# A recommendation tower on one core: late layers a quarter later and split, projection in f16 with its low part taken by TensorE

## The chip, the cores and the metric

The kernel runs on one core of a Trainium2 chip. The metric is the device time of the whole program in microseconds (us). All else here is one profiled execution and three timed runs of the kernel before.

## The reference

For each of 2048 samples, 26 embedding rows of 64 numbers are gathered from 26 tables, projected to 128 numbers and normalised, mixed by a 32x26 matrix and normalised again; a dense vector of 256 is projected and normalised too. All pairs of the 33 rows are multiplied, the 528 products go through a linear layer with a layer norm, and a three-layer perceptron gives one number.

```python
x = layer_norm(dense_t @ Wd.T, gd, bd)
y = layer_norm(einsum('bnd,ed->bne', sparse_t, Ws), gs, bs)
y = layer_norm(einsum('bne,pn->bep', y, Wsi), gsi, bsi)
T = concatenate([x[:, None, :], swapaxes(y, 1, 2)], axis=1)
Z = einsum('bnd,bmd->bnm', T, T)
z = layer_norm(Z[:, TRIL_I, TRIL_J] @ Wl.T, gl, bl) * mask
h = relu(concatenate([z, dense_t]) @ W_top1 + b_top1)
y = relu(h @ W_top2 + b_top2) @ W_top3
```

## The kernel before

The samples go in 16 tiles of 128, each tile in 4 quarters, so there are 64 quarters. A tile's embeddings are 13 chunks (k) of 128 rows by two halves; the quarters take 4, 3, 3 and 3 chunks. Each engine runs a loop over q (STEPS), in an order written out by hand, and semaphores tie the engines together. An engine executes its list strictly in order, so an instruction that waits holds up all that stands behind it.

GpSimd does nothing but gather (L277): 26 indirect DMAs a tile, each of 128 rows, into one of two buffers `emb`. Before the gathers of a quarter it waits until emb_n of the same quarter two tiles back was made (L272).

TensorE, in step q (L443 to L471): `turn` (L306) waits for the quarter's gathers and transposes its chunks into turn_bank, in quarter 1 with the product for x (L295) ahead. ScalarE copies them to emb_t (L505). `g_product` (L318) multiplies them by gram_w; in quarter 2 it also transposes x_n (L329). VectorE multiplies that by the embeddings (L702) and sums it (L705) to the variances; ScalarE takes the root (L480), VectorE the reciprocal (L716) and makes emb_n (L719). `project(q-1)` (L343) makes y_banks from the folded rows of the quarter before; it waits for ScalarE's copy `folded` (L573) and for `tt` (L694). ScalarE squares y (L546), VectorE sums (L728), root and reciprocal follow, and VectorE writes tt in the next step. `gram(q-2)` (L354) makes the pairwise products of 32 samples: 64 small matmuls and 8 more, in f32. ScalarE and VectorE bring them to gram_s (L513, L515, L733). SyncE sends them to HBM and back, regrouped, as `pairs` (L246, L250). `fold(q)` (L332) waits for emb_n and mixes it into fold_bank.

The late layers run once a tile, at fixed lags in quarters behind the tile's first. At lag 7 (quarter 3): ScalarE makes pairs_hi (L535), VectorE pairs_lo (L713), TensorE `interact` (L368, 15 f16 products of 512 columns) into tower_bank, ScalarE the sum of squares (L576) and root. At lag 8 (quarter 0): z_n (L531), `turn_z` (L377) before gram, z_hi (L541), z_lo (L724), and the first half of `hidden1` (L383, 30 f16 products). At lag 9 (quarter 1): its other half, and four relus (L554). At lag 10 (quarter 2): `hidden2` (L397, 16 f32 instructions), two relus (L564), and `last_layer` (L405) behind the fold. At lag 11 (quarter 3): ScalarE's copy of y (L526), for which the next tile's interact waits. tower_bank serves all of these in turn. They stand before the fold, but behind it in quarter 0 and in the last quarter (`folds_first`, L461). An f32 operand shows as two instructions per product.

Of the kernel before, what the change touches and what calls it, by code (L numbers as in the profile page):

```python
# [7 lines left out]
ALU = mybir.AluOpType  # L8
# [43 lines left out]
LAG_INTERACT, LAG_TURN, LAG_HIDDEN1, LAG_HIDDEN2, LAG_OUT = 7, 8, 9, 10, 11  # L52
# [41 lines left out]
PACK_A, PACK_A_W = pack_layout(("ws", E), ("gs", E), ("bs", E), ("ident", P), ("marks", 4), ("gd", 1), ("bd", 1))  # L94
# [5 lines left out]
def build_tower(nc, table, first, ids, pack_a, pack_b, pack_c, dense_t, wl, w1, w2, out):  # L100
    with ExitStack() as ctx:
# [23 lines left out]
        identity, marks = a_sb[:, PACK_A["ident"]], a_sb[:, PACK_A["marks"]]  # L125
        gd_sb, bd_sb = a_sb[:, PACK_A["gd"]], a_sb[:, PACK_A["bd"]]
# [13 lines left out]
        wg_sb = sb("wg_sb", [P, E])  # L140
        bs_hi, bs_lo = sb("bs_hi", [P, E], F16), sb("bs_lo", [P, E], F16)
        wsum_hi, wsum_lo = sb("wsum_hi", [P, PR], F16), sb("wsum_lo", [P, PR], F16)
        bs_rows = sb("bs_rows", [P, E], F16)
# [22 lines left out]
        folded = sb("folded", [P, BS * PR])  # L166
# [33 lines left out]
        fold_done, fold_out = sem("fold_done"), sem("fold_out")  # L200
# [81 lines left out]
        def _(pe):  # L282
# [59 lines left out]

            def project(q):  # L343
                pe.wait_ge(fold_out, q + 1)
                await_(pe, norm_done, q)
                terms = [(bs_rows, wsum_rows[:].rearrange("p s q -> p (s q)")), (wg_sb, folded[:])]
# [21 lines left out]
            def interact(i):  # L368
                await_(pe, yv_out, i)
                pe.wait_ge(pairs_out, i + 1)  # L370
                for k in range(RK):
# [3 lines left out]
                mm.then_inc(z_done, 1)  # L375
# [21 lines left out]
            def hidden2(i):  # L397
                pe.wait_ge(h1_out, i + 1)
                for m in range(KH2):
# [3 lines left out]
                mm.then_inc(h2_done, 1)  # L403
# [22 lines left out]
            def late_layers(q):  # L426
                if (i := late_tile(q, LAG_INTERACT)) is not None:
                    if i == 0:
                        pe.wait_ge(s_w1_ready, 1)
                        pe.wait_ge(parts, 1)  # L430
                    interact(i)
                if (i := late_tile(q, LAG_TURN)) is not None:
                    if i == 0:
                        pe.wait_ge(parts, 2)
                    hidden1(i, (0, 1))
                if (i := late_tile(q, LAG_HIDDEN1)) is not None:
                    hidden1(i, (2, 3))
                if (i := late_tile(q, LAG_HIDDEN2)) is not None:
                    if i == 0:
                        pe.wait_ge(s_w2, 16)  # L440
                    hidden2(i)

            for q in range(STEPS):  # L443
                m = q % NQ
                if q < QUARTERS:
                    turn(q)
                    g_product(q)
                if 1 <= q <= QUARTERS:
                    if q == 1:
                        pe.wait_ge(s_bias, 1)  # L450
                    project(q - 1)
# [378 lines left out]
```

## Time and profile before

| | us |
|---|---|
| device time, median of 3 runs (lowest, highest) | 596.15 (593.15, 600.22) |
| device time of the profiled execution | 600.01 |
| its span, first to last instruction | 598.1 |
| TensorE, GpSimd, VectorE, ScalarE busy | 490.2, 414.0, 396.8, 281.1 |
| mean granted TensorE clock | 0.983 |

The page gives the busy time of each engine. The list of waits says who was idle for whom, the timeline gives start and length of each group of instructions, the windows the busy time and the DMA traffic of a stretch. A start differs from the end of the instruction before it by less than a duration, since instructions overlap in their pipelines: how long a block takes is read from the starts of the blocks.

### The profile page before, as it was taken

Reading aid. Unit: us, or ns where it says so; the run is one execution under the profiler, and the core shown is the slowest. Engines: PE = TensorE matmul, PEld = TensorE weight load, DVE = VectorE, ACT = ScalarE, POOL = GpSimd, SP = SyncE. Lnnn points to the kernel's source line nnn. Section 1 sums busy time; section 2 is a strip of 40 time slices with the busy share of each in tenths; the row PEclk is TensorE's granted clock in tenths of the full one; section 3 lists DMA queues with packets and bytes.
Section 4 is the critical chain, followed back from the end, with each engine's and each line's share of the span. In section 5 each row is a group of like instructions: output and inputs, shape, how many; then the busy total and the mean of one; then the engine's idle time right before and its main releaser. Section 6 shows DMA issues by size and latency. Waiting matters only on the chain.

```text
span 598.1 us, 18580 instructions
## 1 busy us (share of the span) xinstructions
PE 490.2 (82%) x7815; PEld 368.8 (62%) x7815; DVE 396.8 (66%) x671; ACT 281.1 (47%) x743; POOL 414.0 (69%) x420
## 2 busy tenths in 40 slices
PE   0577678888899888888889888888888898889766
PEld 0445456757676666667576766667576766667535
DVE  2778886767668576767677675766676785767610
ACT  1224544545554554545455554545455545545421
POOL 5777877777777777777777777777777777773000
PEclk9989889999999999999999999999999999999987
DMA  8112222222222222222222222222222222222100
GB/s 307 22 23 47 40 47 53 51 58 51 57 45 57 45 59 46 50 52 51 59 47 58 43 56 50 53 46 56 52 52 56 46 59 46 49 45 41 21 17 1
DMA packets 64981, 31.57 MB, mean 53 GB/s; under 512 B 45058, under 2 KB 57603, under 8 KB 64644
## 3 DMA queue, kind: packets, MB, share of 16 engines
q0 software_dynamic: 13312, 13.66, 12.2%
q1 hardware_dynamic: 51156, 13.73, 10.7%
q10 hardware_dynamic: 432, 3.01, 1.3%
q8 instruction: 62, 1.02, 0.7%
q14 instruction: 19, 0.16, 0.1%
HBM read 25.10 MB, written 5.25 MB: 51 GB/s over the span
## 4 chain that ended last, share of the span: by engine, by line
PE 70%; ACT 16%; DVE 9%; issue 3%; DMA 2%; SPq 0%; ACTq 0%
PE y_banks L350 11%; PE prod_bank L327 10%; PE tower_bank L392 9%; PE tower_bank L373 9%; PE fold_bank L338 9%; PE gram_bank L361 7%; PE tower_bank L401 5%; ACT emb_t L505 5%; ACT folded L573 3%; ACT h_t L554 3%; PE turn_bank L315 2%; DMA ids_sb<-in_ids 2%; ACT std L480 2%; ACT junk_z L576 2%; PE tower_bank L408 1%
## 5 line engine op out<-in xcount | busy, mean ns | idle before, releaser
L277 POOL DMA_INDIRECT emb<-in_table,ids_sb x390 | 383.7, 984 | 118.9 <-issue 118.9
L480 ACT ACTIVATE std<-var,eps 128x32 f32<-128x32 f32 (+2 forms) x128 | 40.0, 312 | 164.4 <-DVE var L705 131.8
L327 PE MATMUL prod_bank<-gram_w,emb_t 128*128 128x128 f32 x416 | 64.9, 296 | 62.1 <-ACT emb_t L505 61.2
L327 PEld LDWEIGHTS prod_bank<-gram_w,emb_t 128*128 128x128 f32 x416 | 52.6, 195 | 77.5 <-ACT emb_t L505 77.5
L338 PE MATMUL fold_bank<-fold_w,emb_n 128*128 128x192 f32 (+4 forms) x512 | 85.0, 310 | 6.0 <-DVE emb_n L719 6.0
L702 DVE TENSOR_TENSOR prod<-prod_bank,emb 128x512 f32<-128x512 f32 (+1 forms) x64 | 37.8, 590 | 72.7 <-PE prod_bank L327 67.3
L338 PEld LDWEIGHTS fold_bank<-fold_w,emb_n 128*128 128x128 f32 x512 | 78.1, 193 | 9.6 <-DVE emb_n L719 3.8
L728 DVE TENSOR_REDUCE var<-square 128x32 f32<-128x1024 f32 x64 | 78.0, 1218 | 6.3 <-ACT square L546 2.3
L694 DVE TENSOR_TENSOR tt<-y_banks,rstd 128x1024 f32<-128x1024 f32 x64 | 78.3, 1224 | 2.1
L361 PEld LDWEIGHTS gram_bank<-tt 128*32 128x32 f32 x4096 | 48.4, 110 | 45.3 <-issue 42.1
L350 PE MATMUL y_banks<-folded,wg_sb 64*128 64x512 f32 x256 | 67.2, 604 | 0.0
L546 ACT ACTIVATE square<-y_banks 128x1024 f32<-128x1024 f32 x64 | 64.5, 1008 | 1.6 <-PE y_banks L350 1.6
L573 ACT ACTIVATE folded<-fold_bank 128x512 f32<-128x512 f32 x64 | 38.0, 594 | 49.4 <-PE fold_bank L338 49.3
L361 PE MATMUL gram_bank<-tt 128*32 128x34 f32 x4096 | 57.8, 201 | 2.7 <-DVE tt L694 1.7
L505 ACT ACTIVATE emb_t<-turn_bank 128x512 f32<-128x512 f32 (+1 forms) x64 | 33.1, 517 | 28.6 <-PE turn_bank L315 28.6
L733 DVE COPY_PREDICATED gram_s<-first_sb,gram_bank 128x128 f32<-128x128 int32 x64 | 44.5, 696 | 1.4 <-ACT gram_s L515 1.4
L719 DVE TENSOR_TENSOR emb_n<-emb,rstd 128x512 f32<-128x512 f32 (+1 forms) x64 | 37.9, 592 | 2.2
L705 DVE TENSOR_REDUCE var<-prod 128x8 f32<-128x512 f32 (+1 forms) x64 | 37.5, 586 | 2.2
L277 POOL DMA_INDIRECT emb<-in_table,first_sb x26 | 30.1, 1158 | 12.6 <-issue 7.6
L392 PE MATMUL tower_bank<-z_hi,w_hi 128*128 128x128 f16 x192 | 37.1, 226 | 1.6 <-DVE z_lo L724 1.6
L743 DVE RECIPROCAL rstd<-std 128x32 f32<-128x32 f32 x64 | 22.5, 352 | 22.9 <-ACT std L480 22.9
L392 PE MATMUL tower_bank<-z_lo,w_hi 128*128 128x128 f16 x192 | 37.0, 225 | 0.0
(129 smaller groups left out, 866.9 us busy)
## 6 DMA issues: line engine op xcount, KB each, us to landing
emb<-in_table,ids_sb POOLq DMA_INDIRECT x390
bounce<-gram_s SPq DMA_DIRECT2D x64, 80.0 KB
pairs<-bounce SPq DMA_DIRECT2D x256, 20.0 KB
dense_in<-in_dense_t SPq DMA_DIRECT2D x16, 128.0 KB
wl_sb<-in_wl ACTq DMA_DIRECT2D x1, 1280.0 KB, 7.4
w_sb<-in_w ACTq DMA_DIRECT2D x1, 1280.0 KB, 11.1
w_sb<-in_w SPq DMA_DIRECT2D x1, 512.0 KB, 11.3
emb<-in_table,first_sb POOLq DMA_INDIRECT x26
```

Of the source, the lines that this page charges most:

```text
L277: pool.indirect_dma_start(emb[i % 2][:, k, h, :], None, table[:, :], bass.IndirectOffsetOnAxis(ap=at, axis=0)).then_inc(gathered[i % 2][m] ...
L327: mm = pe.matmul(prod_bank[:, c * P:(c + 1) * P], emb_t[:, k, :], gram_w[:], start=True, stop=True)
L338: mm = pe.matmul(fold_bank[:, c * PR:(c + width) * PR], merged(emb_n[:, k:k + 1, :, :]), fold_w[:, k, s0:s0 + width, :].rearrange("p s q - ...
L350: mm = pe.matmul(y_banks[:, h * 512:(h + 1) * 512], w[rows, :], f[rows, :], start=(n == 0), stop=(n == len(terms) - 1))
L361: pe.matmul(gram_bank[u % 2][PR * j:PR * (j + 1), g * GC:g * GC + TC], t[:, b, 0:PR], t[:, b, :], start=True, stop=True)
L373: mm = pe.matmul(tower_bank[:], u[:, :, :, k].rearrange("p j g -> p (j g)"), w[:, k, :], start=(k == 0 and n == 0), stop=(k == QK and n == 2))
L392: mm = pe.matmul(tower_bank[:, m * P:(m + 1) * P], w[:, k, m * P:(m + 1) * P], u, start=(k == 0 and n == 0), stop=(k == KO + KD - 1 and n ...
L505: act.activation(emb_t[:, chunks_of(m), :].rearrange("p k r -> p (k r)"), turn_bank[:, 0:len(CG[m]) * P], ACT.Copy).then_inc(turned_out, 1)
L546: act.activation(square[:].rearrange("p s q -> p (s q)"), y_banks[:], ACT.Square).then_inc(sq_done, 1)
L573: act.activation(folded[:], fold_bank[:], ACT.Copy).then_inc(fold_out, 1)
L694: dve.tensor_tensor(tt[ti % 2][:, tm * QS:(tm + 1) * QS, 0:PR], y_banks[:].rearrange("p (s q) -> p s q", q=PR), rstd2[:].unsqueeze(2).broa ...
L728: dve.tensor_reduce(var2[:], square[:], AX.X, ALU.add).then_inc(var_done, 1)
```

## The change

The lags of all late layers but the split of the pairs grow by one quarter: pairs_hi and pairs_lo stay at lag 7, now late in the step, interact is at lag 8 (quarter 0), turn_z at 9 (quarter 1, now at the end of the step, behind the fold), hidden1 whole at 10 (quarter 2), hidden2 and the last layer at 11 (quarter 3), the copy of y at 12 (quarter 0, at the head of ScalarE's step). Each of interact, hidden1 and hidden2 is cut in two: a first part (3 of 15 products, 15 of 60, 8 of 16 instructions) stands between the turn and `g_product`, the rest stands behind gram and before the fold. In the last quarter both stand behind the fold.

The projection's f32 product is replaced by three f16 products, of high and low parts. ScalarE copies fold_bank to f16 (fold_hi, in the place of `folded`); TensorE adds minus the identity times fold_hi to fold_bank (`take_high`, in the next step behind the turn), and ScalarE copies what is left to f16 (fold_lo, behind emb_t). The weights are split once, in the setup, by three new VectorE operations, and the first pack grows by a 128x128 matrix. The orders of ScalarE and VectorE are rewritten to match.

```diff
-LAG_INTERACT, LAG_TURN, LAG_HIDDEN1, LAG_HIDDEN2, LAG_OUT = 7, 8, 9, 10, 11
+LAG_PAIRS, LAG_INTERACT, LAG_TURN, LAG_HIDDEN1, LAG_HIDDEN2, LAG_OUT = 7, 8, 9, 10, 11, 12
...
-PACK_A, PACK_A_W = pack_layout(("ws", E), ("gs", E), ("bs", E), ("ident", P), ("marks", 4), ("gd", 1), ("bd", 1))
+PACK_A, PACK_A_W = pack_layout(("ws", E), ("gs", E), ("bs", E), ("ident", P), ("minus", P), ("marks", 4), ("gd", 1), ("bd", 1))
...
-        folded = sb("folded", [P, BS * PR])
+        fold_hi, fold_lo = sb("fold_hi", [P, BS * PR], F16), sb("fold_lo", [P, BS * PR], F16)
...
@@ -340,10 +343,17 @@
                                    start=(n == 0), stop=(n == len(FOLDS[m]) - 1), skip_group_check=True)
                 mm.then_inc(fold_done, 1)
 
+            def take_high(q):
+
+                pe.wait_ge(fold_high, q + 1)
+                pe.matmul(fold_bank[:], minus[:], fold_hi[:], start=False, stop=True,
+                          skip_group_check=True).then_inc(fold_rest, 1)
+
             def project(q):
                 pe.wait_ge(fold_out, q + 1)
                 await_(pe, norm_done, q)
-                terms = [(bs_rows, wsum_rows[:].rearrange("p s q -> p (s q)")), (wg_sb, folded[:])]
+                terms = [(bs_rows, wsum_rows[:].rearrange("p s q -> p (s q)")), (wg_hi, fold_hi[:]),
+                         (wg_lo, fold_hi[:]), (wg_hi, fold_lo[:])]
                 for n, (w, f) in enumerate(terms):
                     for h in range(2):
...
-            def interact(i):
-                await_(pe, yv_out, i)
-                pe.wait_ge(pairs_out, i + 1)
-                for k in range(RK):
+            def interact(i, ks):
+                if ks[0] == 0:
+                    await_(pe, yv_out, i)
+                    pe.wait_ge(pairs_out, i + 1)
+                for k in ks:
                     for n, (u, w) in enumerate(((pairs_hi, wl_hi), (pairs_hi, wl_lo), (pairs_lo, wl_hi))):
                         mm = pe.matmul(tower_bank[:], u[:, :, :, k].rearrange("p j g -> p (j g)"), w[:, k, :],
                                        start=(k == 0 and n == 0), stop=(k == QK and n == 2))
-                mm.then_inc(z_done, 1)
+                if ks[-1] == QK:
+                    mm.then_inc(z_done, 1)
 
             def turn_z(i):
...
@@ -423,50 +437,61 @@
                                        start=(k == 0), stop=(k == KO - 1))
                 mm.then_inc(s_b1_ps, 1)
 
-            def late_layers(q):
+            def first_part(q):
                 if (i := late_tile(q, LAG_INTERACT)) is not None:
                     if i == 0:
                         pe.wait_ge(s_w1_ready, 1)
                         pe.wait_ge(parts, 1)
-                    interact(i)
-                if (i := late_tile(q, LAG_TURN)) is not None:
+                    interact(i, (0,))
+                if (i := late_tile(q, LAG_HIDDEN1)) is not None:
                     if i == 0:
                         pe.wait_ge(parts, 2)
-                    hidden1(i, (0, 1))
-                if (i := late_tile(q, LAG_HIDDEN1)) is not None:
-                    hidden1(i, (2, 3))
+                    hidden1(i, (0,))
                 if (i := late_tile(q, LAG_HIDDEN2)) is not None:
                     if i == 0:
                         pe.wait_ge(s_w2, 16)
-                    hidden2(i)
+                    hidden2(i, (0,))
+
+            def second_part(q):
+                if (i := late_tile(q, LAG_INTERACT)) is not None:
+                    interact(i, range(1, RK))
+                if (i := late_tile(q, LAG_HIDDEN1)) is not None:
+                    hidden1(i, range(1, KH1))
+                if (i := late_tile(q, LAG_HIDDEN2)) is not None:
+                    hidden2(i, (1,))
 
             for q in range(STEPS):
-                m = q % NQ
+                last = q == QUARTERS - 1
                 if q < QUARTERS:
                     turn(q)
-                    g_product(q)
                 if 1 <= q <= QUARTERS:
                     if q == 1:
                         pe.wait_ge(s_bias, 1)
+                    take_high(q - 1)
+
+                if not last:
+                    first_part(q)
+                if q < QUARTERS:
+                    g_product(q)
+                if 1 <= q <= QUARTERS:
                     project(q - 1)
-                if (i := late_tile(q, LAG_TURN)) is not None:
-                    turn_z(i)
                 if 2 <= q < QUARTERS + 2:
                     if q == 3:
                         pe.wait_ge(s_wl_ready, 1)
                     gram(q - 2)
                 if q == 1:
                     setup_products()
-
-                folds_first = m == 0 or q == QUARTERS - 1
-                if not folds_first:
-                    late_layers(q)
+                if not last:
+                    second_part(q)
                 if q < QUARTERS:
                     if q == 0:
                         pe.wait_ge(s_fold_ready, 1)
                     fold(q)
-                if folds_first:
-                    late_layers(q)
+                if last:
+                    first_part(q)
+                    second_part(q)
+                if (i := late_tile(q, LAG_TURN)) is not None:
+                    turn_z(i)
                 if (i := late_tile(q, LAG_HIDDEN2)) is not None:
                     last_layer(i)
...
@@ -517,65 +542,68 @@
 
             for q in range(STEPS):
                 i, m = divmod(q, NQ)
-                if q < QUARTERS:
-                    turn_out(q)
-                if m == 1 and i + 1 < TILES:
-                    x_root(i + 1)
                 if (t := late_tile(q, LAG_OUT)) is not None:
                     act.wait_ge(yv_done, t + 1)
                     act.activation(y_all[0:1, samples(t)].rearrange("o (g j) -> o j g", j=4),
                                    tower_bank[0:1, H2:H2 + P].rearrange("o (j g) -> o j g", j=4),
                                    ACT.Copy).then_inc(yv_out, 1)
+                if q < QUARTERS:
+                    turn_out(q)
+                if 1 <= q <= QUARTERS:
+                    act.wait_ge(fold_rest, q)
+                    act.activation(fold_lo[:], fold_bank[:], ACT.Copy).then_inc(fold_out, 1)
+                if m == 1 and i + 1 < TILES:
+                    x_root(i + 1)
                 if (t := late_tile(q, LAG_TURN)) is not None:
-                    act.wait_ge(z_rstd, t + 1)
-                    act.activation(z_n[:], tower_bank[:, 0:OU], ACT.Copy, scale=rstd3[:]).then_inc(z_scaled, 1)
-                if (t := late_tile(q, LAG_INTERACT)) is not None:
-                    act.wait_ge(regrouped[t % 2], 256 * (t // 2 + 1))
-                    await_(act, z_done, t)
-                    act.activation(pairs_hi[:], pairs[t % 2][:], ACT.Copy).then_inc(pairs_high, 1)
+                    act.wait_ge(z_done, t + 1)
+                    act.activation(junk_z[:], tower_bank[:], ACT.Square, accum_out=var3[:]).then_inc(z_sq, 1)
+                    act.wait_ge(z_sq, t + 1)
+                    sqrt(std3[:], var3[:], 1.0 / O, z_std, eps_z)
                 if q < QUARTERS:
                     act.wait_ge(var1_done, q + 1)
                     sqrt(std1[:, chunks_of(m), :], var1[:, chunks_of(m), :], 1.0, std1_done)
-                if (t := late_tile(q, LAG_TURN)) is not None:
-                    act.wait_ge(zt_done, t + 1)
-                    act.activation(z_hi[:].rearrange("p k b -> p (k b)"), tower_bank[:, 0:OU],
-                                   ACT.Copy).then_inc(zt_out, 1)
                 if 1 <= q <= QUARTERS:
                     act.wait_ge(y_done, q)
                     await_(act, var_done, q - 1)
                     act.activation(square[:].rearrange("p s q -> p (s q)"), y_banks[:], ACT.Square).then_inc(sq_done, 1)
+                if (t := late_tile(q, LAG_TURN)) is not None:
+                    act.wait_ge(z_rstd, t + 1)
+                    act.activation(z_n[:], tower_bank[:, 0:OU], ACT.Copy, scale=rstd3[:]).then_inc(z_scaled, 1)
                 if m == 1 and i + 1 < TILES:
                     x_scale(i + 1)
                 if 2 <= q < QUARTERS + 2:
                     gram_copy(q - 2)
+                if (t := late_tile(q, LAG_PAIRS)) is not None:
+                    act.wait_ge(regrouped[t % 2], 256 * (t // 2 + 1))
+                    await_(act, z_done, t)
+                    act.activation(pairs_hi[:], pairs[t % 2][:], ACT.Copy).then_inc(pairs_high, 1)
+                if m == 2 and i < TILES:
+                    act.wait_ge(dense_got[i % 2], 16 * (i // 2 + 1))
+                    act.activation(by_residue(dense_hi[:, :, samples(i)]), from_sample(dense_in[i % 2][:]),
+                                   ACT.Copy).then_inc(dense_high, 1)
+                if 1 <= q <= QUARTERS:
+                    act.wait_ge(var_done, q)
+                    sqrt(std2[:], var2[:], 1.0 / PR, std_done)
                 if (t := late_tile(q, LAG_HIDDEN1)) is not None:
                     act.wait_ge(h1_done, t + 1)
                     for n in range(KH1):
                         ins = act.activation(h1_t[:, n, :], tower_bank[:, n * P:(n + 1) * P], ACT.Relu,
                                              bias=b1_sb[:, n:n + 1], scale=1.0 / UP)
                     ins.then_inc(h1_out, 1)
-                if m == 2 and i < TILES:
-                    act.wait_ge(dense_got[i % 2], 16 * (i // 2 + 1))
-                    act.activation(by_residue(dense_hi[:, :, samples(i)]), from_sample(dense_in[i % 2][:]),
-                                   ACT.Copy).then_inc(dense_high, 1)
                 if (t := late_tile(q, LAG_HIDDEN2)) is not None:
                     act.wait_ge(h2_done, t + 1)
                     for n in range(KH2):
                         ins = act.activation(h2_t[:, n, :], tower_bank[:, n * P:(n + 1) * P], ACT.Relu,
                                              bias=b2_sb[:, n:n + 1])
                     ins.then_inc(h2_out, 1)
-                if 1 <= q <= QUARTERS:
-                    act.wait_ge(var_done, q)
-                    sqrt(std2[:], var2[:], 1.0 / PR, std_done)
                 if q < QUARTERS:
                     act.wait_ge(fold_done, q + 1)
                     await_(act, y_done, q)
-                    act.activation(folded[:], fold_bank[:], ACT.Copy).then_inc(fold_out, 1)
-                if (t := late_tile(q, LAG_INTERACT)) is not None:
-                    act.wait_ge(z_done, t + 1)
-                    act.activation(junk_z[:], tower_bank[:], ACT.Square, accum_out=var3[:]).then_inc(z_sq, 1)
-                    act.wait_ge(z_sq, t + 1)
-                    sqrt(std3[:], var3[:], 1.0 / O, z_std, eps_z)
+                    act.activation(fold_hi[:], fold_bank[:], ACT.Copy).then_inc(fold_high, 1)
+                if (t := late_tile(q, LAG_TURN)) is not None:
+                    act.wait_ge(zt_done, t + 1)
+                    act.activation(z_hi[:].rearrange("p k b -> p (k b)"), tower_bank[:, 0:OU],
+                                   ACT.Copy).then_inc(zt_out, 1)
                 if q == 2:
...
@@ -635,8 +663,11 @@
             x_inverse(0)
 
             dve.wait_ge(s_wsum_ps, 1)
+            dve.tensor_copy(wg_hi[:], wg_sb[:])
+            dve.tensor_copy(minus[:], minus_sb)
             dve.tensor_copy(bs_hi[:], bs_sb)
             link(dve.tensor_copy(wsum_hi[:], fold_bank[:, 0:PR]))
+            dve.tensor_tensor(wg_lo[:], wg_sb[:], wg_hi[:], ALU.subtract)
             dve.tensor_tensor(bs_lo[:], bs_sb, bs_hi[:], ALU.subtract)
             link(dve.tensor_tensor(wsum_lo[:], fold_bank[:, 0:PR], wsum_hi[:], ALU.subtract))
...
```

In VectorE's loop four pieces move: the reciprocal rstd3 from before the product (L702) to behind x_affine, z_lo from before the sum L728 to behind dense_lo, pairs_lo from before rstd1 to the end of the step (now at LAG_PAIRS), and the reciprocal rstd2 from behind dense_lo to before it.

## Rows read from the trace of the kernel before

**Rows 1.** The page, busy time of each engine over the span.
```profile
PE 490.2 (82%) x7815; PEld 368.8 (62%) x7815; DVE 396.8 (66%) x671; ACT 281.1 (47%) x743; POOL 414.0 (69%) x420
```

**Rows 2.** Waits: engine, line, releaser; us in total, times, longest.
```profile
POOL emb L277 <- issue: 126.5, 415, 0.3
...
PE prod_bank L327 <- ACT emb_t L505: 61.2, 63, 3.1
```

**Rows 3.** Timeline of GpSimd: start, us, line; idle before.
```profile
5.46 1.08 POOL L277 DMA_INDIRECT emb<-in_table,first_sb  x1 [5.02 <-DVE first_sb L610]
...
80.95 0.94 POOL L277 DMA_INDIRECT emb<-in_table,ids_sb  x1 [0.30 <-issue]
...
355.86 1.27 POOL L277 DMA_INDIRECT emb<-in_table,ids_sb  x1 [0.30 <-issue]
...
383.65 1.46 POOL L277 DMA_INDIRECT emb<-in_table,ids_sb  x1 [0.30 <-issue]
...
544.86 0.94 POOL L277 DMA_INDIRECT emb<-in_table,ids_sb  x1 [0.30 <-issue]
```

**Rows 4.** Timeline of TensorE, from one turn of quarter 0 to the next.
```profile
360.85 0.60 PE L315 MATMUL turn_bank<-a_sb,emb 128*128 128x128 f32 x4
363.08 1.16 PE L327 MATMUL prod_bank<-gram_w,emb_t 128*128 128x128 f32 x8 [1.64 <-ACT emb_t L505]
364.17 0.39 PE L350 MATMUL y_banks<-wsum_rows,bs_rows 64*128 64x512 f16 x2
364.40 1.02 PE L350 MATMUL y_banks<-folded,wg_sb 64*128 64x512 f32 x4
365.35 0.55 PE L380 MATMUL tower_bank<-a_sb,z_n 128*128 128x128 f32 x3
...
394.13 0.60 PE L315 MATMUL turn_bank<-a_sb,emb 128*128 128x128 f32 x4
```

**Rows 5.** Timeline of the end: TensorE, ScalarE and VectorE.
```profile
550.78 0.55 PE L315 MATMUL turn_bank<-a_sb,emb 128*128 128x128 f32 x3
...
555.51 1.41 PE L338 MATMUL fold_bank<-fold_w,emb_n 128*128 128x64 f32 x8 [0.74 <-DVE emb_n L719]
...
571.20 2.05 PE L401 MATMUL tower_bank<-h_t,w_sb 128*128 128x128 f32 x16 [1.23 <-ACT h_t L554]
...
574.60 0.39 ACT L526 ACTIVATE y_all<-tower_bank 1x128 f32<-1x128 f32 x1 [0.69 <-PE tower_bank L408]
...
575.55 0.82 DVE L713 TENSOR_TENSOR pairs_lo<-pairs,pairs_hi 128x640 f16<-128x640 f32 x1 [6.13 <-ACT pairs_hi L535]
...
576.52 0.38 PE L373 MATMUL tower_bank<-wl_hi,pairs_hi 128*128 128x512 f16 x1 [1.96 <-DVE pairs_lo L713]
```

**Rows 6.** Windows after the last gather; last columns: clock, DMA share, GB/s.
```profile
547.00:548.25 1.25, 1.25 (x40) 1.23 (x27) 1.09 (x3) 1.25 (x4) 0.00 (x0) 1.00 0.00 0
```

**Rows 7.** Timeline of VectorE beside the two long gathers.
```profile
355.49 0.82 DVE L713 TENSOR_TENSOR pairs_lo<-pairs,pairs_hi 128x640 f16<-128x640 f32 x1
...
383.66 0.68 DVE L739 TENSOR_TENSOR dense_lo<-dense_in,dense_hi 128x256 f16<-128x256 f32 x1
```

**Rows 8.** Chain that ended last (start, us), then groups by line and shape.
```profile
356.46 3.41 PE tower_bank L373 x15
...
368.40 1.67 PE tower_bank L392 x30
...
385.16 0.53 PE tower_bank L408 x4
...
L573 ACT ACTIVATE folded<-fold_bank 128x512 f32<-128x512 f32 x64 | 38.0, 594 | 49.4 <-PE fold_bank L338 49.3
...
L719 DVE TENSOR_TENSOR emb_n<-emb,rstd 128x384 f32<-128x384 f32 x48 | 26.8, 558 | 1.6
...
L724 DVE TENSOR_TENSOR z_lo<-tower_bank,z_hi 128x384 f16<-128x384 f32 x16 | 8.8, 550 | 3.6 <-ACT z_hi L541 3.6
L541 ACT ACTIVATE z_hi<-tower_bank 128x384 f16<-128x384 f32 x16 | 7.8, 490 | 1.3 <-PE tower_bank L380 1.3
```

More of the change, by code:

```diff
@@ L199, in build_tower @@
             sem(n) for n in ("var1_done", "std1_done", "rstd1_done", "emb_scaled"))
[L200 removed]
+        fold_done, fold_high, fold_rest, fold_out = (sem(n) for n in ("fold_done", "fold_high", "fold_rest", "fold_out"))
         y_done, sq_done, var_done, std_done, rstd_done, norm_done = (
@@ L395, in hidden1, with hidden2 @@
                     mm.then_inc(h1_done, 1)
-            def hidden2(i):
-                pe.wait_ge(h1_out, i + 1)
-                for m in range(KH2):
+            def hidden2(i, ms):
+                if ms[0] == 0:
+                    pe.wait_ge(h1_out, i + 1)
+                for m in ms:
                     for k in range(KH1):
@@ L696, in _ @@
                                       rstd2[:].unsqueeze(2).broadcast_to([P, QS, PR]), ALU.mult).then_inc(norm_done, 1)
-                if (t := late_tile(q, LAG_TURN)) is not None:
-                    dve.wait_ge(z_std, t + 1)
-                    dve.reciprocal(rstd3[:], std3[:]).then_inc(z_rstd, 1)
                 if q < QUARTERS:
@@ L710, in _ @@
                     x_affine(i + 1)
-                if (t := late_tile(q, LAG_INTERACT)) is not None:
-                    dve.wait_ge(pairs_high, t + 1)
-                    dve.tensor_tensor(pairs_lo[:], pairs[t % 2][:], pairs_hi[:], ALU.subtract).then_inc(pairs_out, 1)
+                if (t := late_tile(q, LAG_TURN)) is not None:
+                    dve.wait_ge(z_std, t + 1)
+                    dve.reciprocal(rstd3[:], std3[:]).then_inc(z_rstd, 1)
                 if q < QUARTERS:
@@ L721, in _ @@
                                       ALU.mult).then_inc(emb_scaled, 1)
-                if (t := late_tile(q, LAG_TURN)) is not None:
-                    dve.wait_ge(zt_out, t + 1)
-                    dve.tensor_tensor(z_lo[:].rearrange("p k b -> p (k b)"), tower_bank[:, 0:OU],
-                                      z_hi[:].rearrange("p k b -> p (k b)"), ALU.subtract).then_inc(z_parts, 1)
                 if 1 <= q <= QUARTERS:
@@ L736, in _ @@
                         src[:, :, SL:PR].rearrange("p g (k r) -> p g k r", r=4)).then_inc(gram_out, 1)
+                if 1 <= q <= QUARTERS:
+                    dve.wait_ge(std_done, q)
+                    dve.reciprocal(rstd2[:], std2[:]).then_inc(rstd_done, 1)
                 if m == 2 and i < TILES:
@@ L740, in _ @@
                                       by_residue(dense_hi[:, :, samples(i)]), ALU.subtract).then_inc(dense_split, 1)
-                if 1 <= q <= QUARTERS:
-                    dve.wait_ge(std_done, q)
-                    dve.reciprocal(rstd2[:], std2[:]).then_inc(rstd_done, 1)
+                if (t := late_tile(q, LAG_TURN)) is not None:
+                    dve.wait_ge(zt_out, t + 1)
+                    dve.tensor_tensor(z_lo[:].rearrange("p k b -> p (k b)"), tower_bank[:, 0:OU],
+                                      z_hi[:].rearrange("p k b -> p (k b)"), ALU.subtract).then_inc(z_parts, 1)
+                if (t := late_tile(q, LAG_PAIRS)) is not None:
+                    dve.wait_ge(pairs_high, t + 1)
+                    dve.tensor_tensor(pairs_lo[:], pairs[t % 2][:], pairs_hi[:], ALU.subtract).then_inc(pairs_out, 1)
                 if q == 0:
```

8 lines of the change are left out of this document (6 added, 2 removed).

## The prediction

> **What bounds the kernel now.** I read the busy shares first [rows 1]: TensorE 490.2 us of 598.1, GpSimd 414.0, so TensorE looks like the bound with GpSimd far behind. The list of waits [rows 2] corrects the second half. GpSimd has an idle gap before 415 of its 416 gathers, but each is 0.3 us of "issue", and not one of them is a wait for another engine's buffer. So GpSimd never pauses: it is a second serial stream, and its share of 69% hides that. Its timeline [rows 3] has gathers at a pace of 1.25 us (22 of them from 355.86 to 383.65, less 0.33 for the long first one, make 1.248 each). It runs from 5.46 to 545.80 us whatever the others do. 26 gathers a tile at 1.248 are 32.4 us; TensorE's tile, from one four-chunk turn to the next, is 33.3 us (360.85 to 394.13) [rows 4]. Two streams of nearly one length run side by side.
>
> How far apart are they? The gathers that the turn at 360.85 needs end with the one of 355.86, at 357.13: TensorE comes 3.7 us later, and this is the smallest distance I find from tile 2 on; at the last turn it is 550.78 - 545.80 = 5.0 us [rows 3, 5]. A gather's bytes arrive soon after its instruction: after the last gather (end 545.80) nothing moves from 547.00 to 548.25 [rows 6], so the data is there at most 1.2 us after the instruction's end. I take 1.4 with its signal, 3.7 as the upper bound. TensorE so has at most 2.3 us of lead to gain at the smallest distance, and 3.6 at the end. **Past that, a faster TensorE waits for gathers.**
>
> The gathers are not quite at a fixed pace: some take 1.27 or 1.46 us where most take 0.94 [rows 3]. Each long one overlaps a VectorE operation with both inputs in SBUF (pairs_lo at 355.49 for 0.82, dense_lo at 383.66 for 0.68), and ends just after the overlap could have ended [rows 7]. From the 53rd gather (80.95) to the end, 14 tiles take 464.9 us, 33.2 each: 0.8 a tile over the 32.4. The first two tiles have 10.6 us of such loss, mostly under the long setup operations.
>
> The Trainium skill (SBUF — State Buffer, Who interferes with whom) says that a VectorE instruction with two SBUF inputs contends with a GpSimd instruction that reads SBUF, but that a probe of tensor_tensor saw no stalled DMA. By the second statement the gathers would lose nothing and end 10.7 us sooner over these 14 tiles; the rows speak for the first. That other outcome is rival 1 below.
>
> **The projection.** Before: two f16 products (364.17 to 364.40, 0.23 us for both halves) and the f32 ones, 1.18 us together until 365.35 [rows 4]. After: four f16 pairs, 4 x 0.23 = 0.92. That saves 0.26 a quarter, 1.0 a tile. The new take_high is one 512-column f16 product: 15 such take 3.41 us [rows 8], so 0.23 each and 0.9 a tile. TensorE's work is unchanged to 0.1 us a tile. ScalarE gets one more copy of 128x512, 0.594 us [rows 8], in each quarter: 38 us in all, on an engine that is busy 281.1 of 598 [rows 1]. The three new VectorE operations and the wider first pack cost under 1 us in the setup; I take nothing, since the distance above is larger then.
>
> **The order.** What can gain is the wait of the products for ScalarE's copy of the turned rows: 61.2 us, 3.8 a tile [rows 2]; the one at 363.08 is 1.64. TensorE's tile without them is 33.3 - 3.8 = 29.5. New waits, walked by quarter with the durations of rows 4 and 8:
> - Quarter 0: between fold and products stand the last layer (0.53), the turn (0.45), take_high (0.23) and a fifth of the interaction (0.68), 1.9 together; ScalarE needs 0.7 for the high copy and 0.6 for the turned rows, 1.3. Wait 0.1.
> - Quarter 1: no late layer stands there. The x product, the turn and take_high are 1.1 against 1.6: 0.5. Behind the products only project and gram stand (2.0), while the fold needs emb_n (0.56, after a product, a sum, a root behind another root, and a reciprocal), 2.4 after them: 0.4.
> - Quarter 2: the hidden layer's first block needs z_lo, and so fold_hi, z_hi and z_lo in turn (0.6, 0.5, 0.55 with signals) after the fold, against turn_z and the turn (0.8): 1.2.
> - Quarter 3: take_high waits for the high copy, which stands behind the four relus: 0.3.
>
> Sum 2.5, so TensorE alone would do a tile in 32.0 us. Bounds: 30.9 if the waits of quarters 2 and 3 prove nothing, and 34.4 if the second copy were exposed in full in each quarter (4 x 0.6 on top). I take 32.0, since in my walk fold_lo ends 0.4 us or more before the project that needs it.
>
> **So the gathers set the pace.** 32.0 is below 32.4. The tile then costs 32.4 plus what the gathers lose to VectorE. Before, this loss was 0.8. The VectorE operations are the same ones, only their phase against the gathers moves. With a random phase an operation of duration d costs about (d - 0.13)^2 / (2 x 1.25), since a gather that starts inside it is held to its end less 0.13 (0.82 - 0.37 = 0.45 gives 0.33). For three emb_n of 0.56, one of 0.69, pairs_lo, dense_lo and z_lo that is 0.65 a tile. It depends on phases that I cannot work out to 0.2 us; bounds 0 and 1.4. With 0.65 the last gather ends 14 x (0.77 - 0.65) = 1.7 us earlier, at 544.1.
>
> **The tail.** The last turn comes 1.4 after that, at 545.5. From it to the last fold's end: 5.6 instead of 6.1 (555.51 + 1.4 - 550.78) [rows 5]. In the last quarter hidden2 of tile 13 and its last layer stand behind the fold, and ScalarE's relu stands ahead of the high copy: take_high at fold + 3.4, a fifth of the interaction of tile 14, project at + 4.65, gram of quarter 62, the rest of the interaction to + 9.2, tt at + 10.2, gram of the last quarter to + 11.0, turn_z at + 11.1, hidden1 whole (3.4) from + 13.0, relus, hidden2 (571.20 to 573.3 before), last layer, y at + 21.5, and then the interaction of tile 15. Before, that one started at 576.52, fold + 19.6: hidden1 was half done ahead, but pairs_lo (575.55) was late, behind y (574.60) [rows 5]. So 27.1 us from last turn to this start, instead of 25.7: the tail loses 1.4. The rest, 598.1 - 576.5 = 21.6, stays; half its products ran at the 1.2 GHz level, and another pattern there is worth 3 us either way.
>
> Sum: 544.1 + 1.4 + 27.1 + 21.6 = 594.2 us of span, 3.9 below 598.1: 1.7 from the gathers, 3.6 from the distance at the end, less 1.4 of tail. With the 1.9 us that lay outside the span (600.01 - 598.1) it is 596.1 for a profiled execution. The runs shown have their median at 596.15, 3.9 below that execution; I take the difference off the median: 592.3 us, 0.6% faster. A change of under 1% is about what this kernel's measurement cannot tell from none.
>
> **Rivals.**
> 1. The gathers lose almost nothing (0 to 0.2 a tile): 14 x 0.67 = 9.4 us earlier with 0.1, so 596.15 - 11.6 = 584.5. For it: several tiles in a row had only two long gathers, and a slip of 0.2 us moves an operation off one. Against: TensorE's 32.0 is then itself nearly the bound, and phases are as likely to hit. Chance 0.25.
> 2. ScalarE's second round (turn, high copy, take_high, low copy, project) is not hidden. It decides from 0.3 us exposed per quarter, where TensorE passes 33.2 a tile; exposed by 0.5 per quarter, the tile is 34.0 and 15 tiles give + 12 us, with the tail's 1.4: 609.5. For it: every step's ScalarE queue has relus, square and root ahead of these copies, and one blocks all behind it. Against: ScalarE is busy 47%, and the project stands behind products of 0.93 to 1.16 us. Chance 0.12.
> 3. The new phase hits more often, 1.2 us lost a tile: 14 x 0.43 = + 6, so 600. Chance 0.13, included within 1% or just past it.
>
> Forecast 0.50. **Range** 583 to 604: it holds rival 1, the forecast with both bounds of the arrival (2.3 us more) and the clock (3), and rival 3; it leaves out rival 2. The forecast's own range is 588 to 597. Chances: faster by over 1% (under 590.2) 0.36: rival 1 and a fifth of the forecast; within 1% 0.50; slower by over 1% (over 602) 0.14.
>
> **What would show it.** Right: GpSimd still has only 0.3 us gaps and ends at 540 to 549 us; the turns of quarter 0 start 1 to 2 us after their last gather's end, with TensorE idle ahead of them for the first time; the wait of L327 for emb_t falls from 61.2 to under 20 us; the f16 project takes 0.9 us; the whole span gains far less than that wait. Wrong: turns that still come 3.7 us or more after their gathers (TensorE bound after all, rival 2), or a GpSimd that ends before 540 (rival 1). That ScalarE's fold_lo ends after the products would speak for rival 2.

## The result, and the profile after

The changed kernel takes 589.63 us (median of 7 runs, 587.97 to 591.04), the kernel before 595.73 us (7 runs on the same chip). The ratio is 0.9876, 95% interval 0.9844 to 0.9908: 1.2% faster. The forecast was 592.3 us, 0.6% faster, in a range of 583 to 604. The profiled execution took 590.02 us, its span is 588.2.

The page of the changed kernel, busy time of each engine, answers to [rows 1]:

```profile
PE 492.0 (84%) x8007; PEld 367.2 (62%) x8007; DVE 391.3 (67%) x674; ACT 317.7 (54%) x807; POOL 409.3 (70%) x420
```

TensorE has the same work (490.2 before), ScalarE 37 us more, those of the second copies. No busy share tells what changed. The page's chain of what ended last does, before and after:

```profile
PE 70%; ACT 16%; DVE 9%; issue 3%; DMA 2%; SPq 0%; ACTq 0%
```

```profile
POOL 55%; issue 18%; PE 12%; DVE 7%; ACT 5%; DMA 2%; POOLq 0%; SPq 0%; ACTq 0%
```

The bound has moved from TensorE to the gathers on GpSimd, with the 0.3 us of "issue" ahead of each. The waits of the changed kernel (us, times, longest), against [rows 2]:

```profile
POOL emb L280 <- issue: 125.6, 412, 0.3
...
PE turn_bank L318 <- DMA emb<-in_table,ids_sb: 23.8, 25, 1.7
...
PE fold_bank L341 <- DVE emb_n L747: 11.6, 18, 2.9
...
PE prod_bank L330 <- ACT emb_t L530: 9.3, 17, 2.3
...
PE fold_bank L349 <- ACT fold_hi L602: 7.7, 21, 0.5
```

The wait that the change aims at fell from 61.2 to 9.3 us: 52 us gone from TensorE, of which the program got 10. In its place stand 23.8 us of a wait that did not exist before, for gathers, 11.6 for emb_n (6.0 before) and 7.7 for the high copy. TensorE's timeline shows one tile of it, against [rows 4]:

```profile
387.56 0.66 PE L318 MATMUL turn_bank<-a_sb,emb 128*128 128x128 f32 x4 [1.34 <-DMA emb<-in_table,ids_sb]
388.05 0.38 PE L349 MATMUL fold_bank<-fold_hi,minus 128*128 128x512 f16 x1
388.92 1.15 PE L330 MATMUL prod_bank<-gram_w,emb_t 128*128 128x128 f32 x8
390.00 0.39 PE L360 MATMUL y_banks<-wsum_rows,bs_rows 64*128 64x512 f16 x2
...
390.96 0.75 PE L371 MATMUL gram_bank<-tt 128*32 128x34 f32 x63
...
402.83 0.55 PE L318 MATMUL turn_bank<-a_sb,emb 128*128 128x128 f32 x3 [0.61 <-DMA emb<-in_table,ids_sb]
...
420.47 0.66 PE L318 MATMUL turn_bank<-a_sb,emb 128*128 128x128 f32 x4 [1.30 <-DMA emb<-in_table,ids_sb]
```

The product at 388.92 has no wait left. The projection takes 0.96 us (390.00 to 390.96), not 1.18. But the turns of quarters 0 and 2 wait 1.34 and 0.61 us, and the tile is 420.47 - 387.56 = 32.91 us. GpSimd's timeline, against [rows 3]:

```profile
4.68 1.08 POOL L280 DMA_INDIRECT emb<-in_table,first_sb  x1 [4.23 <-DVE first_sb L638]
...
80.01 0.94 POOL L280 DMA_INDIRECT emb<-in_table,ids_sb  x1 [0.30 <-issue]
...
392.40 1.22 POOL L280 DMA_INDIRECT emb<-in_table,ids_sb  x1 [0.30 <-issue]
...
539.34 0.94 POOL L280 DMA_INDIRECT emb<-in_table,ids_sb  x1 [0.30 <-issue]
```

The last gather ends at 540.28. With the 0.3 us that stand between two gathers, 14 tiles take (540.58 - 80.01) / 14 = 32.90 us each: TensorE's tile to 0.01. From tile 3 on, a turn that waits comes 1.4 to 2.0 us after its last gather's end.

### The profile page after: what moved, and what is told of

The parts are those of the page before. It is cut to its first block, busy times and chain, and to the rows that moved or that the text cites. A ratio compares the mean times of both kernels' runs of the same rounds, so it can differ in the third digit from the quotient of the medians.

```text
span 588.2 us, 19031 instructions
## 1 busy us (share of the span) xinstructions
PE 492.0 (84%) x8007; PEld 367.2 (62%) x8007; DVE 391.3 (67%) x674; ACT 317.7 (54%) x807; POOL 409.3 (70%) x420
## 3 DMA queue, kind: packets, MB, share of 16 engines
q0 software_dynamic: 13312, 13.66, 10.9%
## 4 chain that ended last, share of the span: by engine, by line
POOL 55%; issue 18%; PE 12%; DVE 7%; ACT 5%; DMA 2%; POOLq 0%; SPq 0%; ACTq 0%
POOL emb L280 55%; PE tower_bank L404 2%; DMA ids_sb<-in_ids 2%; PE tower_bank L384 2%; PE prod_bank L330 2%; DVE var L752 1%; PE y_banks L360 1%; ACT square L568 1%; PE gram_bank L430 1%; PE tower_bank L414 1%; DVE var L733 1%; DVE prod L730 1%; PE fold_bank L341 1%; ACT h_t L590 1%; ACT fold_hi L602 1%
## 5 line engine op out<-in xcount | busy, mean ns | idle before, releaser
L280 POOL DMA_INDIRECT emb<-in_table,ids_sb x390 | 379.7, 973 | 118.9 <-issue 118.0
L341 PE MATMUL fold_bank<-fold_w,emb_n 128*128 128x192 f32 (+4 forms) x512 | 85.4, 311 | 11.9 <-DVE emb_n L747 11.6
L330 PEld LDWEIGHTS prod_bank<-gram_w,emb_t 128*128 128x128 f32 x416 | 53.9, 199 | 22.0 <-ACT emb_t L530 21.9
L318 PE MATMUL turn_bank<-a_sb,emb 128*128 128x128 f32 x208 | 35.6, 286 | 23.9 <-DMA emb<-in_table,ids_sb 23.8
L602 ACT ACTIVATE fold_hi<-fold_bank 128x512 f16<-128x512 f32 x64 | 37.8, 591 | 30.3 <-PE fold_bank L341 30.2
L318 PEld LDWEIGHTS turn_bank<-a_sb,emb 128*128 128x128 f32 x208 | 24.2, 145 | 30.9 <-DMA emb<-in_table,ids_sb 30.8
L554 ACT ACTIVATE fold_lo<-fold_bank 128x512 f16<-128x512 f32 x64 | 38.0, 594 | 2.0 <-PE fold_bank L349 0.3
```

Source lines behind the costliest of these rows:

```text
L280: pool.indirect_dma_start(emb[i % 2][:, k, h, :], None, table[:, :], bass.IndirectOffsetOnAxis(ap=at, axis=0)).then_inc(gathered[i % 2][m] ...
L318: mm = pe.transpose(turn_bank[:, c * P:(c + 1) * P], merged(emb[i % 2][:, k:k + 1, :, :]), identity)
L330: mm = pe.matmul(prod_bank[:, c * P:(c + 1) * P], emb_t[:, k, :], gram_w[:], start=True, stop=True)
L341: mm = pe.matmul(fold_bank[:, c * PR:(c + width) * PR], merged(emb_n[:, k:k + 1, :, :]), fold_w[:, k, s0:s0 + width, :].rearrange("p s q - ...
L602: act.activation(fold_hi[:], fold_bank[:], ACT.Copy).then_inc(fold_high, 1)
```

## The experiments

Each expectation says what its theories are. G is the same throughout: the gathers set the pace of the changed kernel, and TensorE set that of the kernel before.

**The gathers taken away.** Tiles 2 to 15 reuse the embeddings of tiles 0 and 1; what is left is TensorE's own pace.

```diff
-            for i in range(TILES):
+            for i in range(2):
...
-                pe.wait_ge(gathered[i % 2][m], 32 * len(CG[m]) * (i // 2 + 1))
+                if i < 2:
+                    pe.wait_ge(gathered[i % 2][m], 32 * len(CG[m]))
```

> The changed kernel, with the gathers of tiles 2 to 15 left out in the same way. Theory G (the gathers set its pace): the waits at the turns go, and a tile falls from 32.9 to 32.9 - 1.3 - 0.6 = 31.0 us; the 12 or so tiles that were held give about 23 us and the late last turn its share: 560 to 570 us. Rival T (TensorE is the bound and its waits for gathers only stand in the place of other waits): the other waits come back, the tile stays above 32.4 and the time above 583.

> The kernel before, with the gathers of tiles 2 to 15 left out: they reuse the embeddings of tiles 0 and 1, so most of the output is of other rows. Theory G (before, TensorE's chain was the bound and the gathers ran beside it unseen): the tile stays at 33.0 to 33.3 us and the time within 1% of before, 590 to 601. Rival T (the gathers already set the pace before): the tile falls below 32.4 and the time falls by 10 us or more.

Measured: the changed kernel 566.6 us (ratio to before 0.945, 0.936 to 0.953), the kernel before 586.7 (0.978, 0.969 to 0.988). TensorE's timeline of the changed one, no wait at the turn:

```profile
371.42 0.66 PE L319 MATMUL turn_bank<-a_sb,emb 128*128 128x128 f32 x4
...
402.43 0.66 PE L319 MATMUL turn_bank<-a_sb,emb 128*128 128x128 f32 x4
```

402.43 - 371.42 = 31.01 us a tile, as theory G had it. So the gathers hold 23 us of the changed kernel, and its rival T falls. That the tile is what G had from the two waits alone is in part luck. In the steady tiles the waits at the turns (2.1 us a tile) went, but 1.1 us of other waits came with it: for z_lo, emb_n, the high copy and the second relus. What made up for that is the products themselves, 0.9 us shorter. The kernel before shows the same. It was expected to stay and took 12 us less: its tile went from 33.2 (the mean of tiles 3 to 15) to 32.60, though none of its turns waits for a gather. Its rival asked for a tile below 32.4 and is not met. The 0.6 lies in gram, 72 small products. Quarter 2 of a tile, with gathers and then without:

```profile
380.85 0.88 PE L361 MATMUL gram_bank<-tt 128*32 128x34 f32 x64
381.81 0.28 PE L364 MATMUL gram_bank<-tt,ones 128*32 128x8 f32 x8
382.01 0.60 PE L401 MATMUL tower_bank<-h_t,w_sb 128*128 128x128 f32 x3
```

```profile
374.76 0.75 PE L362 MATMUL gram_bank<-tt 128*32 128x34 f32 x63
...
375.50 0.71 PE L402 MATMUL tower_bank<-h_t,w_sb 128*128 128x128 f32 x4
```

It is 1.16 us against 0.74 until the next block. The mean length of the 64 grams is 1.04 against 0.83, in the changed kernel 1.08 against 0.83: with gathers running, TensorE's gram is 0.8 to 1.0 us a tile longer. Why was not shown; no wait of TensorE for another engine accounts for it.

**One part at a time.** The order alone goes back to the f32 product; the projection alone puts take_high into the old order, between turn and products. The line that tells them apart, in the order alone:

```diff
-                terms = [..., (wg_hi, fold_hi[:]), (wg_lo, fold_hi[:]), (wg_hi, fold_lo[:])]
+                terms = [..., (wg_sb, folded[:])]
```

> The changed kernel with the f32 projection back: one copy of the folded rows by ScalarE, no take_high, no fold_lo. TensorE's project goes from 0.96 back to 1.18 us a quarter, less 0.22 for take_high: equal to 0.1 us a tile. Theory G: the gathers hold either, so the time is that of the changed kernel, 587 to 592. Rival P (the f16 projection is what pays): 593 to 597, the kernel before.

> The kernel before with the f16 projection alone: take_high between turn and products, fold_lo behind emb_t. Theory G with my walk: take_high waits for the high copy, which it shares with emb_t's wait, so 0 to 0.3 us a quarter are added on TensorE's path, and nothing is saved: 594 to 612, nearest 600. Rival P: 588 to 592.

> The new order with the f32 projection, and the gathers of tiles 2 to 15 left out (output of other rows). It gives TensorE's own tile for the order alone; before it was 32.60, the whole change has 31.01. If the order makes the gain and the projection adds nothing (my prediction's sum), 30.8 to 31.2. If the projection makes a part of it, 31.5 to 32.3.

> The old order with the f16 projection, and the gathers of tiles 2 to 15 left out. TensorE's own tile for the projection alone: 32.5 to 32.8 if it saves 1.0 and costs 0.9 a tile as I had summed it; 31.6 to 32.2 if take_high disappears in the wait for the copy of the turned rows, so that only the saving counts.

| TensorE's own tile (no gathers), us | old order | new order |
|---|---|---|
| f32 projection | 32.60 | 30.79 |
| f16 projection | 32.17 | 31.01 |

Without gathers my sum holds in the new order: the projection gains nothing, and costs 0.2 a tile (566.0 us with f32, 567.2 with f16, the profiled execution of each). In the old order it gains 0.4 a tile: take_high stands in the wait for emb_t, which falls from 3.7 to 1.7 us a tile, but waits itself for the high copy (0.7). With gathers both forecasts missed: the order alone took 595.5 us (0.993, 0.990 to 0.997), the projection alone 592.8 (0.988, 0.981 to 0.995). For the second this is its own pace: 32.17 plus the 0.8 of gram is 32.97, the tile in its trace, and its turns come 5 us after their gathers. The order alone is faster on TensorE than the whole change, and slower in the program.

The projection alone has the ratio of the whole change, 0.988, each against the kernel before on its own chip. In us it is 3.2 slower (591.4 to 593.3 in four runs, against 588.0 to 591.0 in seven), but on another chip. So what the order adds to the projection in the program is not settled: nothing by the ratio, 3 us by the times, although it is worth 1.2 us a tile to TensorE.

**Is that the clock?** In the order alone TensorE waits longer in one piece, and then runs slow. Its windows at a turn and at the products behind it (the third last column is the granted clock):

```profile
322.91:325.10 2.19, 2.19 (x7) 1.46 (x8) 0.00 (x0) 0.60 (x1) 1.82 (x2) 0.50 0.33 59
325.10:326.58 1.48, 1.48 (x10) 1.35 (x9) 0.00 (x0) 0.00 (x0) 1.00 (x2) 0.66 0.15 33
```

0.50 is 1.2 GHz, after 2.2 us of idleness ahead of this turn; some 20 us of its steady tiles ran so, none of the changed kernel's. So four products were put ahead of the wait of quarter 0, in both:

```diff
+                if m == 0 and i > 2:
+                    pe.wait_ge(prod_done, q)
+                    for _ in range(4):
+                        pe.matmul(prod_bank[:], bs_rows[:], wsum_rows[:].rearrange("p s q -> p (s q)"), ...)
```

> The new order with the f32 projection, plus four f16 products of 512 columns (0.86 us) just ahead of the wait for the gathers of quarter 0; their result is overwritten. In the order alone TensorE stood idle 2.2 us and more there, and in its steady tiles 18 us ran at 1.2 GHz, where the whole change had none. Theory C (the falling clock is what the order alone loses, the f16 projection's own work pays nothing): the idle stretch is cut to 1.3 us, no stretch of the steady tiles is at 1.2 GHz, and the time falls from 595.5 to 588 to 591. Rival P (the f16 projection pays by its work): 595 to 597, more work on TensorE and no gain.

> The whole change with the same four products. TensorE waits 1.3 us for the gathers at quarter 0, so 0.86 us of work ahead of the wait is hidden, and the clock had not fallen: both theories say the time of the whole change, 588 to 591. A loss of over 1% would mean that the wait is not free.

Measured: 595.5 us and 589.2 us. The clock stayed at 1.0 in all steady tiles of the first, as in these two, and nothing was gained: theory C falls.

```profile
357.29:390.77 33.48, 29.84 (x490) 22.14 (x491) 22.45 (x38) 17.05 (x46) 25.45 (x27) 1.00 0.25 52
390.77:424.01 33.24, 29.77 (x490) 22.11 (x490) 22.52 (x38) 17.18 (x46) 25.44 (x26) 1.00 0.25 52
```

The tile is 33.2 to 33.6 at full clock from tile 6 on. What differs is GpSimd. The time that gathers took over 0.944 us each, from tile 2 on, and what follows (one profiled execution of each, us):

| kernel | lost by gathers | last gather ends | last turn after it | then to the end | span |
|---|---|---|---|---|---|
| before | 10.9 | 545.8 | 5.0 | 47.3 | 598.1 |
| projection alone | 8.3 | 542.4 | 5.1 | 44.0 | 591.5 |
| order alone | 9.6 | 543.8 | 3.7 | 46.0 | 593.5 |
| order alone, four products | 12.0 | 545.6 | 2.4 | 47.2 | 595.1 |
| the change | 6.3 | 540.3 | 2.3 | 45.6 | 588.2 |
| the change, four products | 3.1 | 536.2 | 2.3 | 45.8 | 584.3 |

Read against VectorE's timeline, each long gather from tile 2 on lies on an operation with two SBUF inputs: emb_n, pairs_lo or dense_lo. In the changed kernel there are 24, and each ends 0.81 to 0.83 us after the end of such an operation. tt, prod and z_lo, which read PSUM for one input, hit none in any of these runs, though tt takes 1.2 us. Before, ten dense_lo cost 5.0 us, emb_n and pairs_lo 2.9 each; in the change dense_lo hits nothing and emb_n costs 5.0 over 21 gathers; in the order alone with four products emb_n costs 7.4 and pairs_lo 3.7. So by this count 3.3 of the 5.3 us between the spans of the new order with f16 and with f32 come from the phase, that is, from where VectorE's operations fall against the gathers; the rest is mostly a later last turn (1.4), which may be the clock, and the end (0.4). The four products brought that turn 1.3 us nearer to its gathers, and the gathers lost 2.4 us more: the clock is worth about the first number, not the 5 us and more of theory C. Why a kernel settles in one phase, and how firmly, stays open: the change with four products lost only 3.1 us in its profiled execution, its fastest (586.06), and had no better median.

**A dose of gathers.** A 27th gather a tile, into a tile that nobody reads.

```diff
+                    if m == 3:
+                        await_(pool, spared, 16 * i)
+                        pool.indirect_dma_start(spare[:], None, table[:, :], ...).then_inc(spared, 16)
```

> The kernel before with a 27th gather a tile, into a tile of its own that nobody reads: 20 us more of GpSimd. Theory G: the gathers now set the pace of this kernel too, so turns wait for them, the tile is 33.9 to 34.4, and of the 20 us the 3.3 of distance at the last turn are free: 610 to 616. Rival T (TensorE is the bound with room beside it): under 602.

> The changed kernel with the same 27th gather. Theory G: nothing of the 20 us is hidden, 589.6 + 20 = 607 to 612, and the change's gain over the kernel with 27 is that over the kernel with 26 or less. Rival T: under 600.

Measured: 610.6 us and 609.8 us, two runs each. With one more gather the two kernels are equal within their spread. The kernel before hid 3 us of the 20 (it took 594.0 beside them), the changed one nothing (589.6, on another chip), and the gain is gone. TensorE's waits at the turn, before and changed:

```profile
PE turn_bank L322 <- DMA emb<-in_table,ids_sb: 18.6, 11, 2.3
```

```profile
PE turn_bank L325 <- DMA emb<-in_table,ids_sb: 42.0, 28, 2.7
```

The second also bears on the question of the clock. From tile 3 on TensorE is idle for 2.3 to 2.7 us ahead of every turn of quarter 0, longer than in the order alone, and its steady tiles all ran at full clock. One such turn, and the window from it to the next of its kind:

```profile
400.05 0.66 PE L325 MATMUL turn_bank<-a_sb,emb 128*128 128x128 f32 x4 [2.55 <-DMA emb<-in_table,ids_sb]
```

```profile
400.00:434.20 34.20, 29.33 (x499) 22.14 (x499) 22.45 (x38) 19.35 (x50) 25.93 (x27) 1.00 0.25 51
```

**The holds made short.** If gathers bound the changed kernel, time lost by gathers is all that counts, wherever it is lost. The setup loses most, at operations like this one (changed kernel, GpSimd and VectorE):

```profile
63.73 3.45 POOL L280 DMA_INDIRECT emb<-in_table,ids_sb  x1 [0.30 <-issue]
```

```profile
63.61 2.76 DVE L715 SCALAR_TENSOR_TENSOR wl_lo<-wl_sb,wl_hi 128x2560 f16<-128x2560 f32 x1
```

Four of them were cut into five pieces:

```diff
-                dve.scalar_tensor_tensor(out=low[:], in0=w[:], scalar=float(UP), in1=high[:], op0=ALU.mult,
-                                         op1=ALU.subtract).then_inc(parts, 1)
+                for k in range(RK):
+                    ins = dve.scalar_tensor_tensor(out=low[:, k, :], in0=w[:, k, :], scalar=float(UP),
+                                                   in1=high[:, k, :], op0=ALU.mult, op1=ALU.subtract)
+                ins.then_inc(parts, 1)
```

> The changed kernel with the four long setup operations of VectorE (fold_w, the centring of wl, both low parts of the weights: 2.75 to 2.83 us each, two SBUF inputs) cut into five pieces each. In the profile of the changed kernel a gather that starts inside one of them takes 3.1 to 3.5 us instead of 0.94: 9.4 us in all. Theory G with the hold ending at the end of the piece: each loses at most 0.5, so the gathers of all later tiles come 6 to 8 us earlier and so does the end: 581 to 584. Rival H (the hold lasts as long as VectorE runs such operations back to back): 589 to 591, no change.

> The kernel before with the same pieces. Theory G: the gathers come 6 to 8 us earlier, but TensorE was 3.7 us and more behind them and sets the pace itself, so the time stays within 0.5% of before. If gathers were its bound as well, it falls by 5 us or more.

Measured: the changed kernel 583.85 us, against 598.09 for the kernel before on the same chip: ratio 0.979, 0.975 to 0.982; without the pieces it was 0.988. The kernel before with the pieces: 598.55, ratio 1.000 (0.996 to 1.003). The same work, VectorE (four of the five pieces, the fifth lies past this view's window) and GpSimd of the changed kernel in pieces:

```profile
63.67 2.47 DVE L723 SCALAR_TENSOR_TENSOR wl_lo<-wl_sb,wl_hi 128x512 f16<-128x512 f32 x4
```

```profile
64.02 1.10 POOL L280 DMA_INDIRECT emb<-in_table,ids_sb  x1 [0.30 <-issue]
65.42 0.94 POOL L280 DMA_INDIRECT emb<-in_table,ids_sb  x1 [0.31 <-issue]
```

The hold ends with the piece: the gather takes 1.10 instead of 3.45 us, and the next is not touched. In the first two tiles gathers lose 1.9 us instead of 10.4, the last ends at 531.34 instead of 540.28, and the span is 8.7 shorter. This is the fastest version of the study. The same edit gives the kernel before nothing: its last turn comes 16.0 us after the last gather instead of 5.0. That answers what bounded each of the two.

## Why the prediction was right

- **GpSimd as a second stream of nearly TensorE's length.** Right, and all the rest hangs on it. It was to be seen in the list of waits, where GpSimd waits for nobody, and in no busy share.
- **The project at 0.92 a quarter, take_high at 0.23, work unchanged.** Measured were 0.96 for the project, and TensorE busy 492.0 against 490.2. Without gathers the f16 projection is worth nothing in the new order.
- **TensorE's own tile 32.0.** It is 31.0 alone, and 31.5 beside gathers: the changed kernel in pieces runs tiles of 31.47 us (the turns of quarter 0 at 315.20 and 346.67, and the like) until it reaches the gathers at tile 12. The sum of the new waits, 2.5, was right, and its parts were not: the waits are 2.8 us a tile without gathers and 2.4 in these tiles of the kernel in pieces. The one for z_lo is 0.6 and not 1.2; those for emb_n and for the high copy are 0.6 and 0.5 in place of 0.4 and 0.3, and the last layer's wait for the relus, up to 0.65, stood nowhere in the walk. The tile came out shorter because what remains without waits is 28.2 us alone and 29.1 beside gathers, and not 29.5; I had not known that 0.8 a tile of gram goes with the gathers. The bounds, 30.9 to 34.4, held both, though the lower one was miscounted: without the 1.2 and 0.3 of quarters 2 and 3 it is 30.5.
- **The loss by collisions, 0.65 a tile.** From the 53rd gather to the last one's end are 460.3 us (464.9 before): 0.45 a tile. Right in kind; this term gave 3 us of the 6 by which the span came out below the 594.2 of the sum. The 0.65 leaves out z_lo, which the text counts in; with it the formula gives 0.73. Leaving it out was right, since z_lo reads PSUM and held no gather. The runs lie between 0.2 and 0.9 a tile: the formula has the size and cannot name one.
- **Arrival 1.4 us after the gather's end.** The smallest distances are 1.42 to 1.55. But the last turn came 2.3 after its gather, since quarters 1 and 3 do not wait: 0.9 us against me.
- **The start of the last interaction, 27.1 us after the last turn.** It is 27.05. What comes after took 18.6 us and not 21.6, by the clock alone. The changed kernel's chain:

```profile
569.67 3.45 PE tower_bank L384 x15
...
576.74 4.98 PE tower_bank L404 x60
```

Before, the first took 5.1 and the second 6.3 us (from 576.52 and 585.25, in part at 1.2 GHz). TensorE's idle time ahead of the interaction was 0.5 us, not 2.0. I had kept the old pattern and given 3 us either way; it was worth 3.0.

So the account of the span, 594.2 - 588.2 = 6.0, to 0.1: gathers 3.8 (0.9 by a start that was 0.8 earlier and the first two tiles), clock 3.0, distance - 0.9. Off the median the forecast missed by 2.7 us. It missed by so little because it had taken 3.9 us off for the slow profiled execution of before, part of which may be the same slow clock at the end; for a profiled execution it said 596.1, and 590.0 came. The gain between the medians is 6.1 us, where 3.9 were forecast, and it lies in the class over 1%, which had a chance of 0.36 against 0.50 for the class within 1%. The mechanism was right. That the time came out on the good side is owed to the phase and to the clock, which the forecast could only bound.

Of the rivals, 1 (the gathers lose almost nothing) did not come, though one execution with four products more came near it (0.2 a tile); 2 (ScalarE's second round exposed) is refuted by the tile of 31.0; 3 (1.2 us lost a tile) was met by no run, the most being 0.9 in the order alone with four products. The Trainium skill (SBUF — State Buffer, Who interferes with whom), which reports a probe where tensor_tensor stalled no DMA, does not describe these gathers: they are held in every run by VectorE operations with two SBUF inputs, up to 2.5 us (63.73), and by no other kind from tile 2 on. The trace agrees with its other statement, that a VectorE instruction with two SBUF inputs contends with a GpSimd instruction that reads SBUF: the gather's row names ids_sb, an SBUF tile, among what it reads.

## What to carry to other kernels

Before taking a wait out of the bounding engine, look for an engine that waits for nobody and measure its pitch from start to start: 0.94 us busy with 0.30 between is a serial stream of 1.25 us each, and of the 20 us that the change is worth to TensorE alone (586.7 to 566.6) it let 6 through. Once such a stream is the bound, the cheapest edits are those on what holds it up: five pieces instead of one, in the setup, were worth 5 to 9 us, and four products put into TensorE's wait nothing. Split a change and time its parts with the second stream removed as well as present: the f16 projection is worth nothing to TensorE in the new order, and yet the program with it is 1% shorter in us than with f32 (589.6 against 595.5, on two chips), more than half of it through phase.

## What the runs showed that I had not expected

With gathers running TensorE is slower without waiting for one: 72 small f32 products took 0.83 us alone and 1.04 to 1.08 beside them, 0.8 to 1.0 us a tile. And in the order alone a wait of 2.1 to 2.3 us at a turn was followed each time, in six tiles, by some 3 us at 1.2 GHz, while waits of 2.3 to 2.7 us in the changed kernel with a 27th gather never were. So the length of the one wait does not tell when the clock falls, and what does stays open. Putting work into the wait changed no time, since the gathers set the pace behind it.
